# A two-layer graph network: the first layer's gathered rows as three 16-bit parts, the norm's inverse deviation by Newton steps on VectorE, table work three groups sooner

### What is the reference?

```python
E = stack([src, dst])
# first layer: edges are read as (dst0, src0) = (E[0], E[1])
y   = x @ w1                                   # 6250 x 256
agg = segment_sum(y[E[1]], E[0], 6250)         # 106250 rows of y summed
x1  = layernorm(x + relu(x @ w0 + agg))        # (v - mean) / sqrt(var + 1e-5)
# second layer: relational attention on x1, 8 types, 8 heads of 32
h   = einsum('nf,rof->rno', x1, W)             # tables, 8 x 6250 x 256
s   = leaky_relu(a_src . h[type, src] + a_dst . h[type, dst])
out = segment_sum(h[type, src] * softmax_over_dst(s), dst)
return layernorm(x1 + out)
```

### Which lines change?

1. y is stored as three bf16 parts in a row of 1536 bytes in place of 1024: ScalarE writes the first part with one more copy, GpSimd makes the other two with three operations for each pair of tiles (25 pairs). The gathers fetch the longer rows, the one-hots are bf16, and each column takes six bf16 matmuls of 256 columns in place of two float32 ones.
2. The norm's 1/sqrt is no longer GpSimd's power operation between its gathers: VectorE does it in 11 small operations for each bucket, each one placed between two column additions.
3. Normalising, turning and the table units come three groups sooner.
4. In the sort, the order of the y tiles shifts: the turn of one row is after tile 33 in place of 35, of the other after tile 36 in place of 40. GpSimd's one operation for the sort comes after eight splits.

```diff
-    GOES_AT, Q_AT = 35, 40
+    GOES_AT, Q_AT = 33, 36
+    JUMPS_AT = 8
+    YW = 3 * D // 2
...
-    y_d = dram("y_d", [NP_, D], F32)
+    y_d = dram("y_d", [NP_, YW], F32)
...
+        y_words = [view(local_t, 0, 2, YW), view(region, RW - COLS, 2, YW)]
+        y_parts = [w.bitcast(BF16).rearrange("p t (k n) -> p t k n", k=3) for w in y_words]
...
-            return done_at(t) + (9 if t < BK - 1 else 13)
+            return done_at(t) + (6 if t < BK - 1 else 10)
...
-            return done_at(t) + (10 if t < BK - 1 else 19) + 9 * k // 10
+            return done_at(t) + (7 if t < BK - 1 else 16) + 9 * k // 10
...
+            def inverse_deviation(t, step):
+                par = t % 2
+                root, half = rstd[par][:, :], curve[par][:, :]
+                if step:
+                    v.wait_ge(rstd_made, INVERSE * t + step)
+                else:
+                    v.wait_ge(veps_made, t + 1)
+                    if t >= 2:
+                        v.wait_ge(xn_made, 2 * t - 2)
+                if step == 0:
+                    last = v.tensor_scalar(root.bitcast(I32), veps[par][:, :].bitcast(I32), 1, None, ALU.logical_shift_right)
+                elif step == 1:
+                    last = v.tensor_scalar(root.bitcast(I32), root.bitcast(I32), -1.0, float(0x5F3759DF), ALU.mult, ALU.add)
+                elif step % 3 == 2:
+                    last = v.scalar_tensor_tensor(out=half, in0=root, scalar=-0.5, in1=root, op0=ALU.mult, op1=ALU.mult)
+                elif step % 3 == 0:
+                    last = v.tensor_tensor(half, half, veps[par][:, :], ALU.mult)
+                else:
+                    last = v.scalar_tensor_tensor(out=root, in0=half, scalar=1.5, in1=root, op0=ALU.add, op1=ALU.mult)
+                last.then_inc(rstd_made, 1)
...
-                    if g == done_at(t) + 8:
+                    if g == done_at(t) + (5 if t < BK - 1 else 8):
                         normalise(t)
...
-                sp.wait_ge(y_kept, 2 * it + 2)
+                sp.wait_ge(y_split, 3 * it + 3)
                 sp.dma_start(y_d[2 * it * P:2 * it * P + 2 * P, :].rearrange("(t p) n -> p t n", p=P),
-                             y_two[it % 2]).then_inc(y_stored[it % 2], 16)
+                             y_words[it % 2]).then_inc(y_stored[it % 2], 16)
...
+            def split(it):
+                y, parts = y_two[it % 2], y_parts[it % 2]
+                g.wait_ge(y_kept, 4 * it + 4)
+                g.tensor_tensor(y, y, parts[:, :, 0, :], ALU.subtract).then_inc(y_split, 1)
+                g.wait_ge(y_split, 3 * it + 1)
+                g.tensor_copy(parts[:, :, 1, :], y).then_inc(y_split, 1)
+                g.wait_ge(y_split, 3 * it + 2)
+                g.tensor_tensor(parts[:, :, 2, :], y, parts[:, :, 1, :], ALU.subtract).then_inc(y_split, 1)
+
+            for it in range(ITN):
+                if it == JUMPS_AT:
...
+                split(it)
...
-            def inverse_deviation(t):
...
-                g.tensor_tensor(rstd[par][:, :], veps[par][:, :], minus_half[:, :], ALU.pow).then_inc(rstd_made, 1)
...
                 if tile >= 4 and h == 0:
+                    a.wait_ge(y_split, 3 * (tile // 2) - 3)
                     a.wait_ge(y_stored[par], 16 * ((tile // 2 - 2) // 2 + 1))
                 a.copy(y_two[par][:, h, :], ps[:, tile % 2, 0:D]).then_inc(y_kept, 1)
+                a.copy(y_parts[par][:, h, 0, :], ps[:, tile % 2, 0:D]).then_inc(y_kept, 1)
                 a.copy(sums0[:, tile * D:(tile + 1) * D], ps[:, tile % 2, D:2 * D]).then_inc(y_done, 1)
...
                     for h in range(2):
-                        mm = t.matmul(ps[:, u, h * D:(h + 1) * D], lhsT=sel0[c % SEL][:, u, h * P:(h + 1) * P],
-                                      rhs=rows0[c % RING][:, u, :], start=True, stop=True)
+                        for k in range(3):
+                            mm = t.matmul(ps[:, u, h * D:(h + 1) * D], lhsT=sel0[c % SEL][:, u, h * P:(h + 1) * P],
+                                          rhs=parts0[c % RING][:, u, k, :], start=(k == 0), stop=(k == 2))
                     mm.then_inc(segs0, 1)
```

More of the change, by code:

```diff
@@ L109, in graph_layers @@
         nodes = sb("nodes", [P, NT * AW], F32)
-        RW = 25600
+        RW = 25888
         region = sb("region", [P, RW], F32)
@@ L200, in graph_layers @@
         cells_i = view(region, RW - COLS, COLS).bitcast(I32)
+        y_words = [view(local_t, 0, 2, YW), view(region, RW - COLS, 2, YW)]
+        y_parts = [w.bitcast(BF16).rearrange("p t (k n) -> p t k n", k=3) for w in y_words]
+        assert 2 * YW <= COLS and 2 * YW <= KP
         assert GA + NPAIR * KR // 2 <= RW - COLS
@@ L260, in graph_layers @@
         h_rows = [h_out] + [view(region, o + R * AW * n, R, AW) for n in range(2)]
-        assert 2 * R * AW <= 4 * D * RING
-        rows0 = [view(region, o + 4 * D * n, 4, D) for n in range(RING)]; o += 4 * D * RING
-        sel0 = [view(region, o + 4 * SPAN * n, 4, SPAN) for n in range(SEL)]; o += 4 * SPAN * SEL
+        assert 2 * R * AW <= 4 * YW * RING
+        rows0 = [view(region, o + 4 * YW * n, 4, YW) for n in range(RING)]; o += 4 * YW * RING
+        parts0 = [w.bitcast(BF16).rearrange("p u (k n) -> p u k n", k=3) for w in rows0]
+        sel0 = [view(region, o + 2 * SPAN * n, 2 * SPAN).bitcast(BF16).rearrange("p (u n) -> p u n", u=4) for n in range(SEL)]
+        o += 2 * SPAN * SEL
         assert o <= RW
@@ L279, in graph_layers @@
         rstd = [sb(f"rstd{h}", [P, 2], F32) for h in range(2)]
+        curve = [sb(f"curve{h}", [P, 2], F32) for h in range(2)]
         acc = view(nodes, 0, NT * AW)
@@ L329, in graph_layers @@
         names = """pads_set edges_in acol_in w_in iotas setup sort_ps sort_in y_ps y_done y_kept bt_made masked counted v_made
-            goes_made cells_made scans summed wp_made split_made grids_made at_made at_filled win_v win_a moved halves_made s_near s_made
+            goes_made y_split scans summed wp_made split_made grids_made at_made at_filled win_v win_a moved halves_made s_near s_made
             o_ps y_ready segs0 sel0_near sel0_made added0 pool_turns rows_stored firsts_made step_rows steps_stored
@@ L338, in graph_layers @@
         (pads_set, edges_in, acol_in, w_in, iotas, setup, sort_ps, sort_in, y_ps, y_done, y_kept, bt_made, masked,
-         counted, v_made, goes_made, cells_made, scans, summed, wp_made, split_made, grids_made, at_made, at_filled, win_v, win_a, moved,
+         counted, v_made, goes_made, y_split, scans, summed, wp_made, split_made, grids_made, at_made, at_filled, win_v, win_a, moved,
          halves_made, s_near, s_made, o_ps, y_ready, segs0, sel0_near, sel0_made, added0, pool_turns, rows_stored,
@@ L412, in turn_at, with inverse_at @@
         def turn_at(t):
-            return done_at(t) + (9 if t < BK - 1 else 13)
+            return done_at(t) + (6 if t < BK - 1 else 10)
         LATE = 25
+        INVERSE = 11
+        def inverse_at(t, step):
+            return done_at(t) + (2 if t < BK - 1 else 5) + step // 4, step % 4
         assert all(done_at(t) < NG for t in range(BK)) and done_at(BK - 2) == NG - 1
         def unit_at(t, k):
-            return done_at(t) + (10 if t < BK - 1 else 19) + 9 * k // 10
+            return done_at(t) + (7 if t < BK - 1 else 16) + 9 * k // 10
         def units_of(t):
@@ L768, in _, with add_column @@
             v.wait_ge(y_done, NT)
[L770 to L777, removed]
+            def add_column(k, bucket):
+                v.wait_ge(segs0, k + 1)
+                if k:
+                    v.wait_ge(added0, k)
+                into = sums0[:, ds(bucket * (2 * D), 2 * D)]
+                v.tensor_tensor(into, ps[:, k % 4, :], into, ALU.add).then_inc(added0, 1)
+            def inverse_deviation(t, step):
[18 more added lines that the diff above has]
+                last.then_inc(rstd_made, 1)
             def node_sums(t, at_bucket):
@@ L799, in normalise @@
                 par = t % 2
-                v.wait_ge(rstd_made, t + 1)
+                v.wait_ge(rstd_made, INVERSE * (t + 1))
                 if t >= 2:
@@ L819, in _ @@
                         bucket = [v.snap(r, min_val=0, max_val=BK - 1) for r in bucket_regs[0:some]]
-                    add_columns(g, bucket[4 * (g % 4):4 * (g % 4) + 4])
+                for u in range(4):
+                    if g < NG:
+                        add_column(4 * g + u, bucket[4 * (g % 4) + u])
+                    for t in range(BK):
+                        for step in range(INVERSE):
+                            if inverse_at(t, step) == (g, u):
+                                inverse_deviation(t, step)
                 if g == AT["rows"]:
@@ L1078, in residual_stats @@
                 if it >= 4:
-                    v.wait_ge(rstd_made, ITN + 4 * (it - 4) + 4)
+                    v.wait_ge(rstd_made, INVERSE * BK + 4 * (it - 4) + 4)
                 for h in range(2):
@@ L1230, in _ @@
                         load_nodes(t)
-                    if c == done_at(t) + 8:
```

(19 more changed lines are left out.)

### Where does the old version spend its time?

How to read it: one execution, slowest core, us unless ns; L and a number is a source line. 1 busy time by engine, 2 the same in 40 slices (tenths; PEclk the granted TensorE clock), 3 DMA queues, 4 the chain that set the end, 5 groups by cost and what they waited for, 6 DMA issues and landing times. The chain is left out here.

```text
span 2755.9 us, 38107 instructions
## 1 busy us (share of the span) xinstructions
PE 2311.5 (84%) x9936; PEld 1646.9 (60%) x9936; DVE 1940.9 (70%) x4273; ACT 1620.0 (59%) x3465; POOL 1842.8 (67%) x1875
## 2 busy tenths in 40 slices
PE   8696888999999999999987678788778777877775
PEld 3364666677777777777764455555555555655541
DVE  9895576555565555555552688888888887888887
ACT  4563455566666666666654465666566656665643
POOL 1002577777777777777752777777777777777735
PEclk9897799999999999999998798888988888888888
DMA  5202356864454444544454555555555555555535
GB/s 157 62 22 88 105 132 136 222 200 160 154 162 153 156 145 152 161 153 161 153 130 166 136 140 138 143 145 139 138 142 145 138 138 144 143 138 140 140 90 158
DMA packets 177777, 387.53 MB, mean 141 GB/s; under 512 B 42669, under 2 KB 106867, under 8 KB 171042
## 3 DMA queue, kind: packets, MB, share of 16 engines
q0 software_dynamic: 83888, 233.09, 31.5%
q1 hardware_dynamic: 86626, 99.05, 12.2%
q10 hardware_dynamic: 7056, 52.99, 4.9%
HBM read 302.96 MB, written 82.03 MB: 140 GB/s over the span
## 5 line engine op out<-in xcount | busy, mean ns | idle before, releaser
L1303 POOL DMA_INDIRECT region<-y_d,edge_z x856 | 875.5, 1023 | 474.3 <-issue 235.7
L1348 POOL DMA_INDIRECT region<-ha_d,idx_t x880 | 893.4, 1015 | 310.8 <-issue 238.0
L777 DVE TENSOR_TENSOR nodes<-ps,nodes 128x512 f32 x856 | 592.0, 692 | 506.0 <-PE ps L1695 390.0
L1695 PE MATMUL ps<-region 128*128 128x256 f32 x3424 | 794.7, 385 | 75.9 <-DMA region<-y_d,edge_z 25.5
L1695 PEld LDWEIGHTS ps<-region 128*128 128x128 f32 x3424 | 650.1, 192 | 251.7 <-issue 121.4
L1811 PE MATMUL ps<-region 128*128 128x264 f32 x1760 | 625.5, 487 | 158.4 <-DVE nodes L895 120.1
L1811 PEld LDWEIGHTS ps<-region 128*128 128x128 f32 x1760 | 349.7, 225 | 356.4 <-DVE nodes L895 236.2
L895 DVE TENSOR_TENSOR nodes<-ps,nodes 128x264 f32 x880 | 372.9, 424 | 54.2 <-DVE nodes L895 40.7
L1461 ACT ACTIVATE region<-iota_n,edge_z 128x256 f32<-128x256 f32 x856 | 364.7, 499 | 53.5 <-PE ps L1695 49.5
L1745 PE MATMUL ps<-region,edge_z 128*128 128x512 f32 x784 | 363.0, 592 | 4.3 <-ACT edge_z L1491 2.7
L1503 ACT COPY region<-ps 128x512 f32<-128x512 f32 x196 | 114.7, 587 | 341.8 <-PE ps L1745 286.2
(11 more groups left out here) (265 smaller groups left out, 1880.3 us busy)
## 6 DMA issues: line engine op xcount, KB each, us to landing
ha_d<-region ACTq DMA_DIRECT2D x49, 1056.0 KB, 4.8
region<-near_d SPq DMA_DIRECT2D x55, 512.0 KB, 5.0
region<-ha_d,idx_t POOLq DMA_INDIRECT x880, 2.9
region<-y_d,edge_z POOLq DMA_INDIRECT x856
edge_z<-level_d SPq DMA_DIRECT2D x55, 136.0 KB, 3.3
kl_d<-region SPq DMA_DIRECT2D x8, 903.0 KB, 16.2
edge_z<-kl_d SPq DMA_DIRECT2D x55, 129.0 KB, 2.3
y_d<-edge_z SPq DMA_DIRECT2D x25, 256.0 KB, 3.3
```

The lines of the kernel that those rows point to most:

```text
L777: v.tensor_tensor(into, ps[:, u, :], into, ALU.add).then_inc(added0, 1)
L1303: g.indirect_dma_start(rows0[c % RING][:, u, :], None, y_d, bass.IndirectOffsetOnAxis(ap=y_idx[:, k:k + 1], axis=0), bounds_check=node_bou ...
L1348: g.indirect_dma_start(rows[s][:, k, :], None, ha_rows, bass.IndirectOffsetOnAxis(ap=idx_t[:, B * b + k:B * b + k + 1], axis=0), bounds_ch ...
L1695: mm = t.matmul(ps[:, u, h * D:(h + 1) * D], lhsT=sel0[c % SEL][:, u, h * P:(h + 1) * P], rhs=rows0[c % RING][:, u, :], start=True, stop=True)
```

### How fast was the old version?

| | before |
|---|---|
| time, median of 3 | 2760.15 us |
| the profiled execution's own time | 2757.74 us |
| its span | 2755.9 us |
| PE / DVE / ACT / POOL busy | 84% / 70% / 59% / 67% |
| first gather of y starts | 250.13 us |
| last gather of y starts | 1429.61 us |
| first gather of the second layer starts | 1492.53 us |

### Did it help?

The kernel needs nearly the same time, 0.28% more.

The changed kernel took 2766.66 us (median of 17 runs, 2761.66 to 2774.45), the kernel before 2759.39 us (median of 18). The ratio is 1.0028, with a 95% interval of 1.0020 to 1.0036: slower by 0.28%, some 7 us.

The account below looks back on a forecast made before the run. GpSimd and TensorE were taken to bind the first layer together, with GpSimd's gather pace staying. Gathers -28, backlog -4, table units -6, sort +12 gave -26 us, rounded to 2737 us, range 2712 to 2766.

Parts of the forecast that it names:

- the sort's term: Sort: splits of about 4 us hold one of two buffers longer, y pairs slow to 4 to 6 us: 12 us lost.
- The way to a slower time: Sort pushed back 25 to 30 us, 16-bit products at 0.9 us or more: 2775 us; chance of slower 0.19.
- GpSimd's pace of 1.32 us a gather stays: First layer: 856 gathers x 1.32 = 1130 us, against about 1180 us from first to last gather before.
- a gain of 28 us in the gathers: First layer: power operations and waits for TensorE go from between the gathers, 28 us won.
- the power operations: Gathers of the first layer: 25 x 0.63 = 16 us of GpSimd's power operations go.
- waits for TensorE: Gathers of the first layer: some 10 to 20 us of waits for TensorE go.
- the backlog: After the last gather of the first layer: work left over shrinks by perhaps 4 us.
- three groups of table units: Tail of the first layer: about 3.3 units of four instructions a group leave it, 6 us won.

Follow-up runs that it names:

- Newton steps and earlier tables alone: Kernel before with the norm's 1/sqrt on VectorE and table work three groups sooner, float32 rows and products, no split: 2746.07 us, ratio 0.9959.
- the 16-bit rows and products alone: Changed kernel without splits (constant second and third parts of y), power operation back on GpSimd, normalising and table work at old places: 2751.06 us, ratio 0.9976.

### Why was the prediction wrong?

The forecast was 2737 us, 2712 to 2766, faster; measured was 2766.66 us against 2759.39, slower by 0.28% (ratio 1.0028, 1.0020 to 1.0036). The forecast's own terms, 26 us less than 2760.15 us, give 2734 us and not 2737. By stages the profile changed by +0.3 us in place of -26: the sort cost 18 us more than forecast, the gathers of y gained 5 us less, and the tail (from the last gather of y to the second layer's first) 4 us less, with 0.9 us won in the second layer.

**Main cause: GpSimd's split operations stop VectorE in the sort.** The 75 operations that make the second and third part of y run beside VectorE's work through the sort, and VectorE sets the end of the sort. Up to the first gather its 332 instructions went from 215.0 to 244.9 us of busy time, with the same 24.9 us idle, and the first gather started at 280.3 us in place of 250.1. With these operations alone taken out (a constant in place of the two parts), and longer rows, third copy and 16-bit products left in, the kernel took 2727.5 us (ratio 0.9888 to the kernel before) and the first gather started at 248.0 us. The same operations put on scratch data in the kernel before, with no y buffer waiting for them, cost 31 us (2788.4 us). So they eat all of the 30 us that the change wins elsewhere (2757.5 to 2727.5 us without them).

The Trainium skill, "SBUF — State Buffer", section "Who interferes with whom", states this: VectorE and GpSimd have one pair of SBUF ports in common, as an exclusive lock held for the whole instruction, which VectorE needs in its two-port modes and for the second of two SBUF inputs. The trace agrees: an operation of 0.19 us with two SBUF inputs took 1.11 us and ended 0.03 us after GpSimd's, and an operation of 128x896 with two, which masks the edges, went from 1.09 to as much as 2.03 us. It names `tensor_reduce` as one that never contends; here a reduction of 2.84 us ran at its old length beside three GpSimd operations. The prediction did not reckon with this rule.

**The step that failed: the sort's term, 12 us, measured 30 us.** It was sized from the y pipeline: a split takes about 4 us, holds one of two buffers, and delays the turn (a transposition on TensorE) after tile 36, for which VectorE waits. A split did take 4.4 us (its six groups in the sort sum to 109.0 us, for 25 pairs), but that was luck: undisturbed its three operations take 1.16 + 0.61 + 1.16 = 2.9 us, and the rest is GpSimd standing for VectorE. The turn did make VectorE wait 3.6 us more (5.0 us for 1.4), and other waits shrank by as much. The path of the delay was another. With the splits' operations done aside, so that no buffer was held, the first gather still started at 276.9 us: 28.9 us after that of the kernel without them, by contention between the two engines, and 3.4 us are left for the buffers. The prediction gave GpSimd's work a duration and a place in the chain, and took VectorE's durations as fixed.

**The way to a slower time**, 2775 us, was named with the right size, a sort longer by 25 to 30 us, but this is luck too: it was to come by buffers and GpSimd's one operation of 7 us, and was joined to 16-bit products that cost 0.9 us or more a column. The products cost 0.76 us.

**Right: in the first layer GpSimd and TensorE bind together, and GpSimd's pace of 1.32 us a gather stays.** Forecast was a gain of 28 us in the gathers, 16 from the power operations and some 12 from waits for TensorE; measured were 23.0 us. The power operations gave 16.8 us, but GpSimd's waits for TensorE between the first and the last gather only went from 42.9 to 41.9 us; the gathers' own busy time shrank by 5.7 us (875.5 to 869.8 us), which no term had. The two reliefs need one another: Newton steps and earlier tables alone shortened the gathers by 2.4 us, as the 16.8 us of power operations came back as 17.2 us of waiting for TensorE; the 16-bit rows and products alone by 4.9 us, as TensorE then idled 121.9 us for rows; both together by 21.4 us. The prediction added its terms and did not say that one needs the other.

**The tail** gained 5.9 us, for 10 us forecast (4 for the backlog, 6 for three groups of table units). With the 16-bit products alone, without moving the tables, it gained 1.5 us, so the backlog was worth less than 4 us; with Newton steps and earlier tables alone it gained all of the 5.9 us.

**What stays open:** the stages of the two profiles of the changed kernel sum to +0.3 and +5.7 us against the profile of before, the medians to +7.3 and +6.4 us, and the changed kernel's times scatter more (12.8 us from lowest to highest, against 7.8 us). The sum of the stages explains zero to six of those 7 us. Where the rest arises, no run shows. TensorE's mean granted clock over an execution is lower with the change (0.875 to 0.892, against 0.894 to 0.905 in the kernel before on the same chip); whether that costs time was not tested. Nor was a split on another engine, or at another time, tried.

### What carries over to other kernels?

Before work is put on GpSimd because it is idle, read what VectorE runs at that time: if VectorE bounds the stage and its instructions have two SBUF operands or are casts and scalar operations, GpSimd's operations are paid in VectorE's time too (29 us for 75 of them here), and the profile shows it as longer VectorE instructions, not as waits. Compare VectorE's busy time for the same instructions, before and after. Where two engines bind a stage together, a relief of one shows as a new wait of the other, so try both before either is dropped. A gain behind a stage does not pay for a delay in it unless both are summed on the path from the first instruction.

### What did the runs show of the hardware that was not expected?

- The stall goes both ways, by who came first: GpSimd's cast of 128x512 takes 0.61 us alone and 2.22 us where it starts while a scan of VectorE runs, its subtraction 1.15 us alone and up to 2.96 us in the changed kernel.
- VectorE's predicated copy, which reads one of its operands from PSUM, kept its 1.15 us beside the splits (1155 and 1151 ns mean), while the scan, which only writes to PSUM, grew from 2366 to 2773 ns.
- GpSimd's indirect DMAs kept their 1.32 us whether the rows were 1024 or 1536 bytes long: the mean DMA share rose from 0.52 to 0.69 and the rate from 158 to 210 GB/s (320 to 1420 us), and the gathers' pace did not move.
- Three 16-bit products cost TensorE 0.38 us (541.3 / 4291 x 3) where the float32 one cost 0.46 us (647.5 / 2823 x 2): six for two are only 17% cheaper, at a granted clock of 0.96 for 0.99.
